# Bias and carried sums moved ahead of the full products in a PSUM bank

**Profiler page.** The page is one execution under the profiler, slowest core; times in us unless marked ns, Lnnn a source line. Parts: engine busy times, 40 slices in busy tenths (PEclk is TensorE's granted clock), DMA queues, the critical chain, the costliest instruction groups (busy, mean ns, idle before and its releaser), DMA issues. The chain is left out here.

```text
span 5079.8 us, 71724 instructions
## 1 busy us (share of the span) xinstructions
PE 4064.4 (80%) x25652; PEld 3311.1 (65%) x25652; DVE 2773.9 (55%) x3531; ACT 2409.3 (47%) x3788; POOL 2491.3 (49%) x2479
## 2 busy tenths in 40 slices
PE   7717999998999677788769979768778877887686
PEld 7716777776777566667647757667655666776554
DVE  7705777775777465346635522376622654556332
ACT  0016787875877454355525522236534652355211
POOL 5776666662322277137721167217712770077476
PEclk9858999998999798789968879889889987988655
DMA  2331222123664487554445467685466547754442
GB/s 64 107 87 45 63 62 66 63 70 134 216 216 183 144 249 237 169 169 162 162 151 168 129 181 220 202 262 174 153 199 202 183 142 216 219 167 154 134 135 84
DMA packets 676483, 780.19 MB, mean 154 GB/s; under 512 B 73823, under 2 KB 529201, under 8 KB 676280
## 3 DMA queue, kind: packets, MB, share of 16 engines
q1 hardware_dynamic: 588024, 663.44, 40.4%
q0 software_dynamic: 62720, 101.20, 7.4%
q10 hardware_dynamic: 25536, 12.85, 0.9%
HBM read 467.64 MB, written 312.10 MB: 153 GB/s over the span
## 5 line engine op out<-in xcount | busy, mean ns | idle before, releaser
L1144 POOL DMA_INDIRECT buf<-level,ring_idx x784 | 839.6, 1071 | 301.7 <-issue 210.9
L206 PE MATMUL psum<-center,buf 128*128 128x128 f32 x5880 | 759.8, 287 | 164.5 <-ACT buf L267 121.3
L206 PEld LDWEIGHTS psum<-center,buf 128*128 128x128 f32 x5880 | 727.8, 202 | 213.7 <-ACT buf L267 138.0
L336 DVE TENSOR_REDUCE small<-buf 128x7 f32<-128x896 f32 x560 | 596.8, 1081 | 418.1 <-ACT buf L272 390.2
L199 PE MATMUL psum<-ident,buf 128*128 128x128 f32 x4312 | 631.3, 296 | 213.5 <-DVE buf L330 106.2
L300 ACT ACTIVATE buf<-psum,cols 128x896 f32<-128x896 f32 x560 | 594.0, 1097 | 340.8 <-PE psum L199 339.8
L199 PEld LDWEIGHTS psum<-ident,buf 128*128 128x128 f32 x4312 | 528.1, 153 | 274.0 <-DVE buf L330 139.7
L1595 PE MATMUL psum<-center,buf 128*128 128x128 f32 x1960 | 479.6, 364 | 71.2 <-DVE buf L1710 37.6
L272 ACT ACTIVATE buf<-psum 128x896 f32<-128x896 f32 x420 | 383.3, 921 | 277.3 <-PE psum L206 266.8
L330 DVE TENSOR_TENSOR buf<-psum,small 128x896 f32<-128x896 f32 x448 | 479.1, 1084 | 58.2 <-ACT small L292 56.5
L206 PE MATMUL psum<-w_use,buf 128*128 128x128 f32 x1960 | 485.5, 331 | 10.2 <-ACT buf L317 9.8
(11 more groups left out here) (188 smaller groups left out, 6914.8 us busy)
## 6 DMA issues: line engine op xcount, KB each, us to landing
level<-buf SPq DMA_DIRECT2D x280, 448.0 KB, 3.3
extra<-sums SPq DMA_DIRECT2D x168, 448.0 KB, 4.1
buf<-level SPq DMA_DIRECT2D x168, 448.0 KB, 4.6
sums<-extra SPq DMA_DIRECT2D x140, 448.0 KB, 5.2
buf<-in_x_dram SPq DMA_DIRECT2D x112, 448.0 KB, 3.2
out_dram<-buf SPq DMA_DIRECT2D x112, 448.0 KB, 2.5
buf<-match SPq DMA_DIRECT2D x108, 448.0 KB, 5.4
extra<-match SPq DMA_DIRECT2D x60, 448.0 KB, 5.6
```

The lines of the kernel that those rows point to most:

```text
L206: mm = pe.matmul(ps(j)[:, at], B(j, k)[:, at], m, start=True, stop=not bias)
L336: step(dve.tensor_reduce(small[:, j, 4 if last else 0, :], wide(B(j, 5 if last and not source else 2)), AX_X, ALU.add))
L1144: pool.indirect_dma_start(out=to[:, k * P:(k + 1) * P], out_offset=None, in_=source, in_offset=bass.IndirectOffsetOnAxis(ap=ring_idx[:, b, ...
```

**Starting point.**

| what | value |
|---|---|
| median of 3 runs | 5075.35 us (5066.06 to 5097.13) |
| span of the profiled execution | 5079.8 us |
| TensorE busy | 4064.4 us, 80% |
| VectorE busy | 2773.9 us, 55% |
| ScalarE busy | 2409.3 us, 47% |
| GpSimd busy | 2491.3 us, 49% |
| bias products of the node chain | 980, 223.4 us busy, 228 ns mean |
| carried sums | 1176, 199.1 us busy, 240 ns mean |

**Task.**

```python
# layer 1 (relational): a message for every edge
obj_lin = obj_vecs @ W_obj.T + b_obj
rel_lin = rel_vecs @ W_rel.T + b_rel
msg = relu(obj_lin[src] + rel_lin + obj_lin[dst])
aggr = segment_sum(msg, dst)
# layer 2 (sage), twice
agg = segment_sum(x[src], dst) / max(deg, 1)
y = x @ W_self.T + agg @ W_neigh.T + b
# between the layers
x = (h - mean(h)) / sqrt(var(h) + 1e-5)
```

**Modification.**

`add_bias` writes the bias of a whole bank with one product: `ones3` against the 3 rows of bias, repeated along 4 or 3 tiles, so a group has two of them in the place of seven. They start the bank, and the full fp32 products then accumulate onto it. The carried sums of the joined levels stay seven to a group, but all stand ahead of the centring products. Only the last product of a bank carries the stop flag there.

```diff
+BANK = 4
+def last_of_bank(t):
+    return t in (BANK - 1, G - 1)
+
+def add_bias(pe, out, ones, bias, row):
+
+    for lo, hi in ((0, BANK), (BANK, G)):
+        pe.matmul(out[:, lo * P:hi * P].rearrange("p (k d) -> p k d", d=P), ones[:, :],
+                  bias[:, row, :].unsqueeze(1).to_broadcast([3, hi - lo, P]), start=True, stop=False)
...
         def times(k, m, bias=False):
 
+            if bias:
+                add_bias(pe, ps(j), self.ones3, self.bias3, 1)
             for t in range(G):
                 at = slice(t * P, (t + 1) * P)
-                mm = pe.matmul(ps(j)[:, at], B(j, k)[:, at], m, start=True, stop=not bias)
-                if bias:
-                    mm = pe.matmul(ps(j)[:, at], self.ones3[:, :], self.bias3[:, 1, :], start=False, stop=True)
+                mm = pe.matmul(ps(j)[:, at], B(j, k)[:, at], m, start=not bias, stop=not bias or last_of_bank(t))
             return mm
...
                     pe.wait_ge(dve_s[j], DVE_.at(it, "copy_a"))
+                    add_bias(pe, ps(j), ones3, bias3, 0)
                     for k in range(G):
                         o, at = ps(j)[:, k * P:(k + 1) * P], slice(k * P, (k + 1) * P)
-                        pe.matmul(o, B(j, 5)[:, at], w_use[:, 0, :], start=True, stop=False)
-                        pe.matmul(o, extra[:, j, at], w_use[:, 1, :], start=False, stop=False)
-                        mm = pe.matmul(o, ones3[:, :], bias3[:, 0, :], start=False, stop=True)
+                        pe.matmul(o, B(j, 5)[:, at], w_use[:, 0, :], start=False, stop=False)
+                        mm = pe.matmul(o, extra[:, j, at], w_use[:, 1, :], start=False, stop=last_of_bank(k))
...
+            def carries(j, alone):
+
+                for t in range(G):
+                    at = slice(t * P, (t + 1) * P)
+                    mask, rows = carry_in[j][:, 1, at], carry_in[j][:, 0, at]
+                    mm = pe.matmul(ps(j)[:, at], rows if alone else mask, mask if alone else rows,
+                                   start=t in (0, BANK), stop=alone and last_of_bank(t))
+                return mm
...
-                        mm = each_tile(j, [(carry_in[j][:, 0, :], carry_in[j][:, 1, :])])
+                        mm = carries(j, alone=True)
...
                     if joined:
                         pe.wait_ge(carry_got[j], 32 * it + 32)
-                    mm = each_tile(j, [(B(j, 1), C)] + [(carry_in[j][:, 1, :], carry_in[j][:, 0, :])] * joined)
+                        carries(j, alone=False)
+                    mm = each_tile(j, [(B(j, 1), C)], opened=joined)
...
                     pe.wait_ge(act_s[j], ACT_.at(it, "copy_x"))
-                    mm = each_tile(j, [(B(j, 1), w_use[:, 4, :]), (B(j, 4), w_use[:, 5, :])], bias=True)
+                    add_bias(pe, ps(j), ones3, bias3, 1)
+                    mm = each_tile(j, [(B(j, 1), w_use[:, 4, :]), (B(j, 4), w_use[:, 5, :])], opened=True)
```

More of the change, by code:

```diff
@@ L1588, in _, with each_tile @@
             I, C = ident[:, :], center[:, :]
-            def each_tile(j, terms, bias=False):
+            def carries(j, alone):
[5 more added lines that the diff above has]
+                return mm
+            def each_tile(j, terms, opened=False):
                 for t in range(G):
@@ L1594, in each_tile @@
                     for n, (a, b) in enumerate(terms):
[L1595 to L1598, removed]
+                        last = n == len(terms) - 1
+                        mm = pe.matmul(ps(j)[:, at], a[:, at], b, start=(n == 0 and not opened),
+                                       stop=last and (not opened or last_of_bank(t)))
                 return mm
```

**Predicted.** TensorE was taken to set the pace in the node phase. Savings of 78, 70, 50 and 22 us made 220 us, less some 20 for the clock: 200 us saved, so 4875 us, range 4740 to 5010.

**Effect.** Change in run time: -6.9%.

The changed kernel takes 4723.05 us (median of four runs, 4716.09 to 4728.39) against 5070.7 us for the kernel before on the same chip: a ratio of 0.9307, with a 95% interval of 0.9280 to 0.9334. The medians are 347.7 us apart: the profiled execution of the kernel before lies above its median.

The account below looks back on a forecast made before the run.

Parts of the forecast that it names:

- TensorE bounds the 52 node groups, and a group saves 1.65 us: Node phase: TensorE sets the pace; a group's update product falls from 3.93 to 2.3 us, 78 us over 52 groups.
- The two wide bias products: Node phase: the two openings of a group were estimated to add about 0.7 us to its full products' 1.56 us.
- The other 88 groups of the node chain at half of that, 70 us: Remaining 88 groups, where TensorE is less the limit: half of 1.5 us a group saved, 70 us.
- 56 groups of two joined levels (0 and 1) at 0.9 us, 50 us: Two joined levels, with carried sums: 0.9 us saved in each of 56 groups, 50 us.
- Message and update products of the edge stages (levels 2 and 4) at 0.4 us, 22 us: Message and sage of the edge stages: 0.4 us saved in each of 56 groups, 22 us.
- Nothing from the last joined level (5): Last joined level: counted as no saving, since GpSimd scatters there.
- The clock takes back 20 us: Whole kernel: granted clock stands below 1.00 where TensorE idles, so it takes some 20 of the 220 us back.
- The strongest way to the slower side: Node phase: fewer small products let the clock fall, slowing every product, ending at 5135 us; slower by over 1% 0.03.

**Why the prediction was wrong in its size.**

The main cause of the gain: a matmul whose operands have 3 or 6 rows, set between products of 128 rows, costs TensorE 0.575 us a tile where the full product alone costs 0.22 us. In the trace neither its own weight load nor that of the full product behind it starts ahead of its matmul, as loads between products of 128 rows do by 0.10 us. Taking such products from between the full ones cut the update product of a group of seven tiles from 3.93 to 2.15 us. It isn't their number, their type or their place at one end: with all small products put behind the full ones, seven to a group, the kernel took 4719.77 us, and with the bf16 bias product left between the full ones but widened to 128 rows (one run) 4725.0 us, both the time of the changed kernel (4723.05 us). The runs varied the rows for the bias alone; that the carried sums, of 6 rows, cost for the same reason is by analogy, while that they cost by standing in between is measured.

Faster was forecast, with 4875 us and a range down to 4740; it was 4723.05 us, below the range. Two terms of the sum failed: the stages that add the carried sum into the tile of the centring product (the joined levels) were put at 50 us and gave 147.7, and the clock was to take back 20 us and gave some 70 instead. Point by point:

- **TensorE bounds the 52 node groups, and a group saves 1.65 us.** Right: it saved 1.78 us, and the 52 groups gave 76.7 us where 78 were forecast. The two wide bias products were put at 0.7 us and took 0.48 (807.19 to 807.67).
- **The other 88 groups of the node chain at half of that, 70 us.** The sum was near (88.2), its parts were not. The 28 source groups gave 70.7 us, not about 22; the 60 groups that run beside a gather gave 17.5, not about 48. GpSimd sets the pace beside a gather. In four of the five gathers its 784 indirect transfers are busy for 834.8 us with 301.7 us idle just before them, 1.45 us each, so the 196 of one gather take 284 us, and these stages take 280 to 286 us with or without the change; the fifth has 196 transfers of another tensor and took 296.3 us before and 295.3 after. The page before had the same row (839.6 and 301.7 us), so this could be read ahead. The source groups have no such transfers, and TensorE was busy there for 95 of each 100 us of their steady part before.
- **56 groups of two joined levels (0 and 1) at 0.9 us, 50 us.** This was the step that failed most: they gave 147.7 us. The discount was set without reading those stages. In level 0 TensorE had no idle time between groups, and 6.28 us a group (2120.42 to 2126.70) became 5.22 (four groups in 20.88 us, 1997.92 to 2018.80), where TensorE now waits 0.4 to 0.6 us for ScalarE in a group. In level 1, at full clock, 9.14 us a group (2709.52 to 2718.66) became 7.30 (2501.03 to 2508.33). At full clock that is 30 and 52 us for 28 groups each; of the remaining 66 us, some 60 are the clock, by the estimate below.
- **Message and update products of the edge stages (levels 2 and 4) at 0.4 us, 22 us.** Level 4 gave 45.2 us, since TensorE ran there without a gap: a group took 6.70 us before (4305.86 to 4312.56) and 5.21 after. The message stage of level 2 waits for a gather, whose transfers run for 276 of its 289 us before, and gave 4.2 us.
- **Nothing from the last joined level (5).** Right: 3.1 us, and the scatter took 275.7 us both times.
- **The clock takes back 20 us.** Wrong in its sign. It was read as falling where TensorE idles, so that less work would mean less clock. Something of that kind is seen: beside the gather of level 1 the clock fell from 0.92 to 0.89, but there GpSimd sets the pace, and the updates of level 1 ran at 0.86 where they ran at 0.91 with TensorE's time filled up by seven extra full products a group. The alternation had cost more. In levels 0 and 1 the clock fell within the stretches that alternate: before, in level 1, at 2721.01 in the midst of carried sums and centring products, a full fp32 product (two records) went from 0.49 to 0.80 us. Against the 0.91 of the run with extra full products the alternation had level 1 at 0.75, and the time that lies between that run and the kernel before is, after 6 us a stage for the work that it lacks, 46 us in level 1, 14 in level 0 and 11 in the source groups. With a one-row fp32 product between the full ones the node groups went from 0.99 to 0.80 at 97% busy. So the clock added some 70 us to the gain, an estimate from one run.

The strongest way to the slower side, 5135 us by a falling clock in the node phase, did not come: the clock there is 0.99 in both.

**What to carry to other kernels.**

A matmul of few rows between full ones cost here, beside its own time, two weight loads that were no longer hidden: 0.25 us a tile more than the same product padded with zeros to 128 rows (0.575 against 0.33 us). Put such products together at either end of the accumulation, opening the bank once; both ends gave the whole gain. Padding the operands gave it too, though it was tried for the bias alone, with the carried sums put together. Before a saving is carried to a stage with a discount, read from that stage's own rows which engine is idle: three stages with the same edit (the updates of levels 0, 1 and 5) gave 47, 100 and 3 us.

**What the runs showed of the hardware that was not expected.**

- A product of few rows between full ones: 0.575 us a tile with bf16 and 3 rows, 0.83 us with fp32 and 1 row, 0.33 us with bf16 and 128 rows. Seven products of 3 rows in a row cost 0.49 us together, 0.07 us each.
- The Trainium skill, page "TensorE: Matmul & The Clock Gate", section "The mechanism" of its part on packing small matmuls, says that weight loads overlap with running matmuls only where the row groups differ. Here loads of 128 rows start 0.10 us ahead of their own matmul, with a 128-row product running, and loads between 3 and 128 rows do not; the measurement decides for this pattern. A load into the background weight buffer, which the same section allows ahead as well, would fit it; no run here shows which buffer was used.
- The granted clock fell while TensorE was 97% busy, in stretches where products of 1 row alternate with full ones (0.80 over 975 us). The same page of the Trainium skill, section "What's actually happening", names two levels of the clock, 1.2 and 2.4 GHz; the trace agrees, with a granted clock of 1.00 from 820 to 830 us, where a full product takes 0.49 us, and of 0.50 from 831.5 to 833 us, where it takes 0.79. What in these stretches makes the clock fall stays open. Alternation by itself isn't enough: in the node groups of the kernel before, 3.93 of each 14.79 us alternate with products of 3 rows, and the clock there is 0.99.
